# Second attention: the stores of band probabilities move from SyncE's queue to ScalarE's

## The edit

The store of a tile's band probabilities is taken out of SyncE's order and issued by ScalarE on its own DMA queue, after the step that follows the four exponentials of the tile. Before it ScalarE waits for its own exponentials and for the REL load of the same tile of the unit before, whose DRAM slot the store may overwrite. The other DMAs stay on SyncE in the same order.

```diff
@@ block.sync @@
-            def store_probs(u, t):
-                g = 4 * u + t
-                sp.wait_ge(pb_done, 4 * (g + 1))
-                if slot_before[g] is not None:
-                    h = slot_before[g]
-                    sp.wait_ge(p_loaded[h % 4], 16 * (h // 4 + 1))
-                sp.dma_start(PS[ps_slot[g], :, :, band_cols(u, t)], BD[g % 8][:, :, band_cols(u, t)]).then_inc(p_stored[g % 4], 16)
-
...
                 probs, bias = -1 <= p < NU - 1, p < NU - 2
-                if probs:
-                    store_probs(p + 1, 0)
                 if bias:
                     store_bias(p + 2, 0)
-                if probs:
-                    store_probs(p + 1, 1)
-                if bias:
                     load_bias(p + 2, 0)
                     store_bias(p + 2, 1)
-                if probs:
-                    store_probs(p + 1, 2)
-                if bias:
                     load_bias(p + 2, 1)
                 if probs:
                     store_rows(p + 1)
-                    store_probs(p + 1, 3)
                 if bias:
                     store_bias(p + 2, 2)
                     store_bias(p + 2, 3)
@@ block.scalar @@
+            def store_probs(u, t):
+                g = 4 * u + t
+                act.wait_ge(pb_done, 4 * (g + 1))
+                if g >= 4:
+                    act.wait_ge(p_loaded[g % 4], 16 * (g // 4))
+                act.dma_start(PS[ps_slot[g], :, :, band_cols(u, t)], BD[g % 8][:, :, band_cols(u, t)]).then_inc(p_stored[g % 4], 16)
+
             for t in range(4):
                 probs(0, t)
+                store_probs(0, t)
             for s, (u, kind, j, lo, f0) in enumerate(steps):
...
                 for pu, pt in probs_after[s]:
                     probs(pu, pt)
+                for pu, pt in probs_after[s - 1] if s else []:
+                    store_probs(pu, pt)
+            for pu, pt in probs_after[len(steps) - 1]:
+                store_probs(pu, pt)
             take_o(NU - 1)
```

## What the kernel has to compute

```python
rel = jnp.tril(idx[:, None] - idx[None, :])     # index clipped to the 256 rows of embk, embv
att = einsum('bhtd,bhsd->bhts', q, k) * scale + einsum('bhtd,tsd->bhts', q, embk[rel])
att = softmax(where(causal, att, -inf))
y = einsum('bhts,bhsd->bhtd', att, v) + einsum('bhts,tsd->bhtd', att, embv[rel])
y = y.transpose(0, 2, 1, 3).reshape(B, T, C) @ w_proj
```

## Baseline

| what | before |
|---|---|
| time, median of 3 runs | 3963.35 us (3963.35 to 3964.5) |
| profiled execution: time, span | 3959.51 us, 3957.7 us |
| granted TensorE clock, mean | 0.919 |
| busy over the whole span: TensorE, VectorE, ScalarE | 3215.7, 2720.1, 2338.5 us |
| second attention, 2750 to 2900 us: TensorE, VectorE, ScalarE busy | 127.16, 98.69, 98.64 us of 150 |
| same stretch: granted clock, DMA share, rate | 0.93, 0.81, 255 GB/s |

### Profiler output for the unedited kernel

One profiled execution on the slowest core, in us unless ns is written; L12 is line 12 of the kernel. 1 busy time (PEld: TensorE's weight loads), 2 busy tenths in 40 slices (PEclk: granted clock), 3 DMA queues, 4 the chain that ended last, 5 costly groups with the idle time before them and its releaser, 6 DMA issues. The chain is left out here.

```text
span 3957.7 us, 56447 instructions
## 1 busy us (share of the span) xinstructions
PE 3215.7 (81%) x18962; PEld 1282.7 (32%) x18962; DVE 2720.1 (69%) x5154; ACT 2338.5 (59%) x4193; POOL 196.2 (5%) x273
## 2 busy tenths in 40 slices
PE   5638999999999999985657379798887979798866
PEld 3311222222222222224434134443443434444422
DVE  5749888888888888834444366767585867668333
ACT  2205777777777777773333147575666767576645
POOL 2320000000000000011100100000000000000011
PEclk9868999999999999997778689899999999999989
DMA  4321010110101010000014786978778797877201
GB/s 124 103 84 35 9 36 15 34 35 9 36 13 36 9 36 9 5 5 12 0 68 147 186 285 228 276 224 271 234 248 264 249 269 241 257 231 261 83 11 43
DMA packets 364656, 467.27 MB, mean 118 GB/s; under 512 B 36896, under 2 KB 340096, under 8 KB 361344
## 3 DMA queue, kind: packets, MB, share of 16 engines
q1 hardware_dynamic: 364416, 464.15, 37.5%
HBM read 248.78 MB, written 214.70 MB: 117 GB/s over the span
## 5 line engine op out<-in xcount | busy, mean ns | idle before, releaser
L540 DVE TENSOR_REDUCE b_MX<-b_pS 128x2 f32<-128x1024 f32 x1024 | 1202.3, 1221 | 205.7 <-PE b_pS L461 205.7
L523 ACT ACTIVATE b_PT<-b_pST 128x512 f32<-128x512 f32 x2048 | 1063.7, 603 | 439.8 <-PE b_pST L480 439.7
L480 PE MATMUL b_pST<-b_QS,b_KS 98*128 98x512 bf16 (+1 forms) x2048 | 622.2, 386 | 6.6 <-ACT b_PT L523 6.3
L921 ACT ACTIVATE f_PT<-f_pST 128x768 f32<-128x768 f32 (+3 forms) x480 | 340.0, 718 | 396.9 <-PE f_pST L866 393.8
L492 PE MATMUL b_pO<-b_PT,b_V 128*32 128x512 f32 x4096 | 545.6, 605 | 0.1
L958 DVE TENSOR_REDUCE f_MX<-f_pS 128x1 f32<-128x512 f32 (+3 forms) x896 | 473.5, 584 | 104.5 <-PE f_pS L828 102.4
L924 ACT ACTIVATE f_PT<-f_pST 128x1024 f32<-128x1024 f32 (+2 forms) x448 | 371.1, 865 | 82.8 <-PE f_pST L854 81.3
L461 PE MATMUL b_pS<-b_KS,b_QS 64*128 64x512 bf16 x2048 | 333.4, 394 | 76.3 <-DMA b_KS<-QKS 45.1
L828 PE MATMUL f_pS<-f_KS,f_QS 96*128 96x512 bf16 (+3 forms) x896 | 285.1, 359 | 91.3 <-DVE f_RB L954 63.3
L480 PEld LDWEIGHTS b_pST<-b_QS,b_KS 98*128 98x128 bf16 (+1 forms) x2048 | 157.9, 97 | 617.0 <-ACT b_PT L523 529.7
L964 DVE CUSTOM_DVE_ANT_0 f_BD<-f_pS,f_BD 128x384 f32<-128x384 f32 (+2 forms) x512 | 256.1, 529 | 131.8 <-PE f_pS L834 122.3
(11 more groups left out here) (202 smaller groups left out, 2862.9 us busy)
## 6 DMA issues: line engine op xcount, KB each, us to landing
f_BD<-RS SPq DMA_DIRECT2D x128, 768.0 KB, 5.2
PS<-f_BD SPq DMA_DIRECT2D x112, 768.0 KB, 5.2
RS<-f_RB SPq DMA_DIRECT2D x128, 512.0 KB, 5.8
f_REL<-PS SPq DMA_DIRECT2D x128, 512.0 KB, 8.4
QKS<-a_PARTS SPq DMA_DIRECT2D x32, 384.0 KB, 3.7
b_QS<-QKS SPq DMA_DIRECT2D x384, 32.0 KB, 2.1
b_KS<-QKS SPq DMA_DIRECT2D x96, 128.0 KB, 2.9
QKS<-e_PARTS SPq DMA_DIRECT2D x32, 384.0 KB, 3.6
```

The costliest lines, as they stand in the source:

```text
L480: nc.tensor.matmul(pST[n % ST_BANKS][:, :], KS[u // UNITS % 2][rows, h, j * P:(j + 1) * P], QS[u % 4][rows, h, :], start=True, stop=True). ...
L523: nc.scalar.activation(PT[s % PTS][:, h, :], pST[(QUAD * s + h) % ST_BANKS][:, :], ACT.Exp).then_inc(exp_done, 1)
L540: nc.vector.tensor_reduce(part, bank[:, :, :], AX_X, ALU.max).then_inc(item_taken, 1)
L921: nc.scalar.activation(PT[s % PTS][:, 2 * hh:2 * hh + 2, cols], pST[hh][:, :, cols], ACT.Copy).then_inc(exp_done, 1)
```

## Forecast, written ahead of the run

In the second attention TensorE (busy 127 of 150 us) and the DMA engines (0.81 of the time) were taken as near their limit. The terms -10 + 10 + 12 gave +12 us, so 3975 us, range 3935 to 4012.

## Timing with the edit

New time over old: 1.0143, so slower.

The changed kernel takes 4020.01 us (median of 4 runs, 4014.92 to 4026.55) against 3963.65 us before: ratio 1.0143, 95% interval 1.0125 to 1.016, so 56 us slower. The forecast was slower too, by 12 us, with a range to 4012 us that does not hold the result.

A forecast was written before the change was run, and what follows sets the result against it.

The forecast's parts named there:

- ScalarE waits for the REL load at the start of units with I = 3: +12 us: Second attention, eight I = 3 units: ScalarE stands 6 us, some 3 if loads start sooner, part covered; +12 us in sum.
- The new queue and the freed SyncE: -10 us: Second attention: SyncE loses its waits for exponentials, while stores on a second queue compete with VectorE's awaited stores; 10 us gained.
- SyncE freed of waiting for exponentials, 181.2 us: SyncE's order in the second attention: 181.2 us of waiting for ScalarE's exponentials goes, but little of it sets the end.
- The issue of 128 stores on ScalarE: +10 us: ScalarE: 128 stores at 0.33 us of issue are 42 us, mostly inside waits for TensorE; a quarter stays, +10 us.
- The way to the other side, 3930 us by earlier stores of position rows: Freed SyncE issues position-row stores early enough to cut VectorE's 102.5 us of waits by a third: about 3930 us.

## Afterwards

### Why the prediction had the direction right and the size wrong

The main cause of the 56 us is that ScalarE took over, with the stores, their wait for a load of the unit before (the REL load, which brings stored band probabilities back), and that this load lands late at the start of a unit with I = 3. The second cause is that stores on a queue of their own take a share of the DMA engines from the one store that VectorE waits for, that of position rows (products of queries and position vectors, copied by VectorE for the units ahead). Cut into the stage's 32 units (four heads, one block I of 512 queries each), the units with I = 3 became 33.7 us longer in sum and those with I = 0, in which the next keys and values are loaded, 24.1 us: 57.8 of the 59.0 us by which the span grew. With more DRAM slots, so that the wait finds its load landed, the kernel took 3986.15 us; with the 28 stores that fall beside the loads of keys and values back on SyncE it took 4000.4 us; with both it took 3967.73 us beside 3967.41 us for the kernel before.

- *ScalarE waits for the REL load at the start of units with I = 3: +12 us.* The mechanism, the place and the tile were right; the size is the first step that failed. The 6 us read from the schedule were halved because SyncE, freed, would start the loads 2 to 3 us sooner, and halved again because part would be covered. In the unit that was read line by line SyncE did start them 3.0 us sooner (1.3 us after ScalarE's copy that begins the unit, in place of 4.3), but ScalarE's store was let go only 9.0 us after that. And nothing was covered: seven units, not eight, grew by 4.2 to 5.6 us each, about the wait itself (4.05 to 5.31 us), 33.7 us in sum. The wait put alone into the old kernel cost those units 43.6 us (one run).
- *The new queue and the freed SyncE: -10 us.* This step had the wrong sign. The prediction said that stores on a second queue compete with the stores that VectorE waits for, and then counted a gain. Measured: the I = 0 units lost 24.1 us, nearly all of it in those that load keys and values, and VectorE's wait for stores of position rows went from 100.2 to 129.0 us. Moving back to SyncE only the 28 stores that fall in seven such units brought that wait to 103.2 us and the loss of these units to 5.2 us; about as much is left with both changes (4.7 us), and where it comes from was not shown.

  In those seven units the store of position rows took 19.3 us in the mean before, 22.4 us after, and 19.5 us with the 28 stores moved back. Where it shared the DMA engines with a store on ScalarE's queue, from 2886 to 2888 us, SyncE's queue moved 124 packets with 0.15 MB and ScalarE's 125 with 0.67 MB. The Trainium skill says in "DMA: Bandwidth & Descriptors", section "Queues, rings and completion order", that each DMA engine takes turns, packet by packet, between the queues that have work. The trace agrees in this stretch; it does not from 2871 to 2883 us, where no packet of ScalarE's queue moved although a store had been issued there at 2874.76, and why stays open.

  For one store of probabilities it was the place in the queue that decided and not the time of issue: on SyncE it was issued 3.4 us behind the store of rows and landed after it, on ScalarE 7.3 us behind and landed first. The next one was held back on SyncE until the store of rows had landed. What each of the two is worth was not told apart.
- *SyncE freed of waiting for exponentials, 181.2 us.* That little of it sets the end was right, and it was less than counted. SyncE's waits for VectorE's copies grew by 149.5 us and for its row maxima by 68.6 us, since VectorE's work was what it had to wait for next. With 100 stores on ScalarE and both losses taken away the ratio to before is 0.9999 (0.9989 to 1.001), so no gain could be measured.
- *The issue of 128 stores on ScalarE: +10 us.* No cost could be measured. The issue stayed at 0.33 us, but ScalarE has some 390 us of waiting for TensorE to hide it in; the I = 2 units, which have their stores on ScalarE too, are 50.6 us before and after. In the forecast this +10 and the -10 above cancelled, so that their errors did not show in its sum.
- *The way to the other side, 3930 us by earlier stores of position rows.* It did not come: without a store of probabilities ahead of it the store of rows went out only 0.4 us sooner behind the load of values (0.6 us after it, 1.0 us before the change), with the REL, key and value loads still ahead of it in the queue, and it took 3.1 us longer in the mean.

### What to carry to other kernels

When a DMA moves to an engine that computes, its waits move too. Ask for each when it is met at the place of the move, and count that time in full if the engine feeds the one that bounds; here slack at other places did not cover it. Where the DMA engines are full, one queue is also a priority: what stood behind an urgent transfer can overtake it once it has a queue of its own.

### What the runs showed of the hardware that was not expected

- A store on a second queue can land before one that was issued ahead of it on the first. In all seven units with loads of keys and values two stores of 768 KB, issued by ScalarE while a store of 512 KB on SyncE's queue was on its way, landed before it. In the unit shown they took 13.5 and 11.0 us, and the smaller store 23.9 us.
- Two queues with work moved the same number of packets, 124 and 125 in 2 us, and not the same bytes (0.15 and 0.67 MB): there the queue with the smaller packets lost.
- Issuing a store on ScalarE took 0.33 us in the median (0.32 to 0.61 us), SyncE's 0.36 us before. With 100 of them on ScalarE, and without the two losses, the time was 0.9999 of before (0.9989 to 1.001).
